# Identity and mask generated on GpSimd, low parts of k, u and q ahead of two layer-norm tiles, and three small reorderings in a fused attention and FFN block

**Trace summary.** One profiled execution on the slowest core, in us unless ns is written; L12 is line 12 of the kernel. 1 busy time (PEld: TensorE's weight loads), 2 busy tenths in 40 slices (PEclk: granted clock), 3 DMA queues, 4 the chain that ended last, 5 costly groups with the idle time before them and its releaser, 6 DMA issues.

```text
span 323.1 us, 6968 instructions
## 1 busy us (share of the span) xinstructions
PE 311.1 (96%) x2583; PEld 245.9 (76%) x2583; DVE 216.1 (67%) x768; ACT 125.3 (39%) x201; POOL 134.1 (42%) x127
## 2 busy tenths in 40 slices
PE   8999699999999999999999999998998999999996
PEld 3876587978787787888778788776787868687885
DVE  7985468663876978387686739698785763372554
ACT  2455422416144241615425162555536175552000
POOL 0534631603243240416256245658886222595000
PEclk9999899999999999999999999999999999999999
DMA  7936681210901530091053205725611000120352
GB/s 234 325 101 104 114 173 36 67 35 3 165 6 32 114 85 6 2 155 49 23 108 88 56 3 103 161 67 121 112 69 37 0 4 0 64 67 2 112 184 97
DMA packets 15849, 26.53 MB, mean 82 GB/s; under 512 B 2324, under 2 KB 3700, under 8 KB 15816
## 3 DMA queue, kind: packets, MB, share of 16 engines
q1 hardware_dynamic: 15816, 26.08, 33.2%
HBM read 16.83 MB, written 2.10 MB: 59 GB/s over the span
## 4 chain that ended last, share of the span: by engine, by line
PE 83%; DVE 8%; DMA 2%; SPq 2%; issue 2%; ACT 1%; DVEq 0%
PE bank L702 33%; PE bank L811 19%; PE bank_pair L779 5%; PE bank_pair L590 4%; PE bank_pair L591 4%; PE bank_pair L592 4%; PE bank_pair L766 3%; PE bank_pair L730 3%; PE bank_pair L783 2%; PE bank_pair L737 2%; PE bank_pair L763 2%; DMA stack<-qsplit 2%; PE bank_pair L623 1%; PE bank L711 1%; DVE bank_pair L1113 1%
## 5 line engine op out<-in xcount | busy, mean ns | idle before, releaser
L702 PE MATMUL bank<-xsplit,w 64*128 64x512 f32 x1056 | 140.2, 395 | 0.8 <-DVE g L1097 0.8
L702 PEld LDWEIGHTS bank<-xsplit,w 64*128 64x128 f32 x1056 | 104.6, 187 | 14.0 <-issue 2.1
L1113 DVE CUSTOM_DVE_ANT_0 bank_pair<-bank_pair,mask 128x256 f32<-128x256 f32 (+1 forms) x256 | 82.8, 393 | 31.4 <-PE bank_pair L730 29.9
L1236 POOL TENSOR_SCALAR_AFFINE_SELECT p<-p 128x512 f32<-128x512 f32 (+1 forms) x48 | 38.1, 800 | 102.7 <-ACT p L951 102.4
L951 ACT ACTIVATE p<-bank_pair 128x1024 f32<-128x1024 f32 x48 | 48.4, 1026 | 51.3 <-PE bank_pair L763 50.1
L811 PE MATMUL bank<-w,xsplit 64*128 64x512 f32 x336 | 41.7, 390 | 0.3 <-PE bank L811 0.2
L1200 POOL TENSOR_TENSOR w<-raw,w 128x512 fp32r<-128x512 f32 x22 | 28.3, 1295 | 22.0 <-ACT w L864 21.9
L811 PEld LDWEIGHTS bank<-w,xsplit 64*128 64x128 f32 x336 | 32.9, 184 | 6.0 <-issue 1.5
L1113 DVE DVE_READ_ACCUMULATOR2_ANT rowmax<- 128x1 f32 x256 | 36.2, 142 | 0.0
L933 ACT ACTIVATE u_t<-bank 128x512 f32<-128x512 f32 x22 | 13.2, 599 | 49.6 <-PE bank L711 49.6
L811 PE MATMUL bank<-w,wq_s 64*128 64x512 f32 x192 | 24.8, 391 | 0.0
(11 more groups left out here) (118 smaller groups left out, 417.7 us busy)
## 6 DMA issues: line engine op xcount, KB each, us to landing
stack<-qsplit SPq DMA_DIRECT2D x48, 128.0 KB, 4.4
raw<-in_w13T SPq DMA_DIRECT2D x22, 256.0 KB, 3.2
raw<-in_w2T SPq DMA_DIRECT2D x11, 256.0 KB, 3.0
g<-in_x SPq DMA_DIRECT2D x8, 256.0 KB, 4.8
raw<-in_xT SPq DMA_DIRECT2D x8, 256.0 KB, 2.9
outT<-p SPq DMA_DIRECT2D x7, 256.0 KB, 2.2
raw<-in_wq SPq DMA_DIRECT2D x4, 256.0 KB, 4.4
stack<-mrow SPq DMA_DIRECT2D x64, 4.0 KB
```

What stands on the lines that cost most here:

```text
L702: mm = pe.matmul(bank[2 * half + w][:, :], w13[rows, t % 2, w, w_part, c * P:(c + 1) * P], x_parts(c, half)[m_part][rows], start=not strai ...
L1113: last = nc.vector.tensor_tensor_reduce(out=scores, in0=scores, in1=m, scale=1.0, scalar=-3.0e38, op0=ALU.add, op1=ALU.max, accum_out=out)
L1236: nc.gpsimd.affine_select(out=v, in_=v, compare_op=ALU.is_ge, fill=0.0, base=0, pattern=[[0, nh], [1, P]], channel_multiplier=-1).then_inc ...
```

**Old kernel.**

- median of 3 runs (lowest to highest): 322.9 us (322.8 to 324.49)
- the profiled execution's own time: 324.88 us
- its span in the profile: 323.1 us
- TensorE (PE) busy: 311.1 us (96%)
- VectorE (DVE) busy: 216.1 us (67%)
- ScalarE (ACT) busy: 125.3 us (39%)
- GpSimd (POOL) busy: 134.1 us (42%)
- chain that ended last, share of TensorE: 83%
- mean granted clock of TensorE: 0.995

**Task.**

```python
# x: (4, 256, 512); 32 heads of 16; one k and one v head shared by all query heads
xn = layernorm(x)                                  # no affine part, eps 1e-5
q = (xn @ wq).reshape(4, 256, 32, 16); k = xn @ wk; v = xn @ wv
probs = softmax(causal(q k^T / 4)); s = (probs v).reshape(4, 256, 512) @ wo
lora(x, w, a, b) = x w^T + 2 * (x a^T) b^T         # rank 16
h = silu(lora(xn, w1, A1, B1)) * lora(xn, w3, A3, B3)      # hidden 1376
g = silu(lora(h, w2, A2, B2))
return x + s * g
```

**Patch.** The identity and the mask are made by GpSimd with a memset and affine selects each, and their two DMAs and the input `consts` go. The float32r copy of the identity is made by ScalarE instead of VectorE. One of four warm-up products of 512 columns becomes one of 256. The normalisation of tiles becomes a step of its own (`xn`), and tiles 6 and 7 come after the low parts of k, u and q. SyncE issues the four moves of u's high part ahead of k's move. The last w2 product (`ba`, 5) goes from k = 6 to k = 7 of the down projection, and the split of the last wq tile from step 6 to step 3 of unit slot 1. GpSimd's split of wkv also waits for two normalised tiles.

```diff
-WARM_UP = 4
+WARM_UP = 3
...
-                if n == 1 and half == 0 and k % 2 == 0 and k // 2 + 2 <= HT // 2:
+                if n == 1 and half == 0 and k in (2, 4, 7):
                     group.append(("ba", k // 2 + 2))
...
-             ("bn", 4), ("bn", 5), ("bn", 6), ("bn", 7), ("stats", 2), ("ln", 2), ("ident",),
-             ("kcopy", 0), ("klo", 0), ("ulo", 0), ("qevict", 0), ("qevict", 1), ("vcopy", 0), ("spread", 0), ("qmove", 0)]
+             ("bn", 4), ("bn", 5), ("bn", 6), ("bn", 7), ("stats", 2), ("ln", 2),
+             ("xn", 4), ("xn", 5), ("kcopy", 0), ("klo", 0), ("ulo", 0), ("qevict", 0), ("qevict", 1),
+             ("xn", 6), ("xn", 7), ("vcopy", 0), ("spread", 0), ("qmove", 0)]
...
-            if s in (0, 1) and k == 6:
+            if (s, k) in ((0, 6), (1, 3)):
                 steps += [("w", "wq", s + 2)]
...
             def spread_keys(half):
-                sp.wait_ge(k_ready, half + 1)
-                sp.dma_start(kst[UPPER:UPPER + EXP_ROWS, cols].bitcast(F32), kst[0:EXP_ROWS, cols].bitcast(F32)
-                             ).then_inc(k_moved[half], 16)
                 sp.wait_ge(u_hi, half + 1)
                 for blk, part in ((0, 0), (1, 0), (2, 1)):
                     if part == 1:
+                        sp.wait_ge(k_ready, half + 1)
+                        sp.dma_start(kst[UPPER:UPPER + EXP_ROWS, cols].bitcast(F32),
+                                     kst[0:EXP_ROWS, cols].bitcast(F32)).then_inc(k_moved[half], 16)
                         sp.wait_ge(u_lo, half + 1)
...
-            sp.dma_start(ident[:], consts[:, 0:P]).then_inc(const_in, 16)
...
-            sp.dma_start(mask[:], consts[:, P:3 * P]).then_inc(mask_in, 16)
...
             for _ in range(WARM_UP):
                 idle(HALF)
-            pe.wait_ge(const_in, 16)
+            idle(SEQ)
+            pe.wait_ge(ident_ready, 1)
...
+            act.wait_ge(ident_ready, 1)
+            for rows in ROWS:
+                last = nc.scalar.copy(ident_r[rows, :], ident[rows, rows])
+            last.then_inc(ident_r_ready, 1)
...
-                elif kind == "ident":
-                    dve.wait_ge(const_in, 16)
-                    for rows in ROWS:
-                        last = nc.vector.tensor_copy(ident_r[rows, :], ident[rows, rows])
-                    last.then_inc(ident_ready, 1)
...
+            nc.gpsimd.memset(ident[:], 1.0).then_inc(ident_ones, 1)
+            pool.wait_ge(ident_ones, 1)
+            nc.gpsimd.affine_select(out=ident[:], in_=ident[:], compare_op=ALU.is_ge, fill=0.0, base=0,
+                                    pattern=[[1, P]], channel_multiplier=-1).then_inc(ident_upper, 1)
+            pool.wait_ge(ident_upper, 1)
+            nc.gpsimd.affine_select(out=ident[:], in_=ident[:], compare_op=ALU.is_ge, fill=0.0, base=0,
+                                    pattern=[[-1, P]], channel_multiplier=1).then_inc(ident_ready, 1)
+            nc.gpsimd.memset(mask[:], 0.0).then_inc(mask_zeros, 1)
+            pool.wait_ge(mask_zeros, 1)
+            nc.gpsimd.affine_select(out=mask[:, P:2 * P], in_=mask[:, P:2 * P], compare_op=ALU.is_ge, fill=NEG, base=0,
+                                    pattern=[[-1, P]], channel_multiplier=1).then_inc(mask_ready, 1)
...
+                    if step[1] == "wkv":
+                        pool.wait_ge(xn_ready, 2)
```

More of the change, by code:

```diff
@@ L134, in output @@
         return out
-    steps = [("bn", 0), ("bn", 1), ("stats", 0), ("ln", 0), ("bn", 2), ("bn", 3), ("w", "wkv", 0), ("xt", 0), ("xt", 1),
-             ("bridge",), ("stats", 1), ("ln", 1), ("w", "wq", 0), ("w", "wq", 1), ("head", 0, 0), ("xlo", 0), ("xlo", 1),
+    steps = [("bn", 0), ("bn", 1), ("stats", 0), ("ln", 0), ("xn", 0), ("xn", 1), ("bn", 2), ("bn", 3), ("w", "wkv", 0),
+             ("xt", 0), ("xt", 1), ("bridge",), ("stats", 1), ("ln", 1), ("xn", 2), ("xn", 3),
+             ("w", "wq", 0), ("w", "wq", 1), ("head", 0, 0), ("xlo", 0), ("xlo", 1),
              ("xt", 2), ("xt", 3), ("head", 0, 1), ("head", 1, 0), ("xlo", 2), ("xlo", 3), ("head", 1, 1),
              ("w", "w13", 0), ("w", "w13", 1), ("lora", 0), ("kv", 0), ("q", 0), ("q", 1),
-             ("bn", 4), ("bn", 5), ("bn", 6), ("bn", 7), ("stats", 2), ("ln", 2), ("ident",),
-             ("kcopy", 0), ("klo", 0), ("ulo", 0), ("qevict", 0), ("qevict", 1), ("vcopy", 0), ("spread", 0), ("qmove", 0)]
+             ("bn", 4), ("bn", 5), ("bn", 6), ("bn", 7), ("stats", 2), ("ln", 2),
+             ("xn", 4), ("xn", 5), ("kcopy", 0), ("klo", 0), ("ulo", 0), ("qevict", 0), ("qevict", 1),
+             ("xn", 6), ("xn", 7), ("vcopy", 0), ("spread", 0), ("qmove", 0)]
     for i in (0, 1, 2, 3):
@@ L226, in raw_loads, with mixed_block_kernel @@
     return loads
-def mixed_block_kernel(nc, x, xT, wq, wkv, wo, w13T, w2T, B13, lora2, consts, outT):
+def mixed_block_kernel(nc, x, xT, wq, wkv, wo, w13T, w2T, B13, lora2, outT):
     steps = plan()
@@ L289, in mixed_block_kernel @@
         y = p0[:].rearrange("p a e b q -> p (a e b q)").rearrange("p (n t) -> p n t", n=4)
-        const_in = sem("const_in")
+        ident_ones = sem("ident_ones")
+        ident_upper = sem("ident_upper")
         ident_ready = sem("ident_ready")
-        mask_in = sem("mask_in")
+        ident_r_ready = sem("ident_r_ready")
+        mask_zeros = sem("mask_zeros")
+        mask_ready = sem("mask_ready")
         b13_in = [sem(f"b13_in{i}") for i in range(len(LORA_TILES))]
@@ L744, in max_rows @@
                 if u == 0:
-                    pe.wait_ge(ident_ready, 1)
+                    pe.wait_ge(ident_r_ready, 1)
                 pe.wait_ge(m_ready, u + 1)
@@ L1012, in layernorm @@
                                                     op0=ALU.add, op1=ALU.mult))
-                for i in range(*LN_GROUPS[h]):
-                    nc.vector.tensor_scalar(xn_tile(i), x_tile(i), mv[:, i, 0:1], lnv[:, 3, i:i + 1],
-                                            ALU.subtract, ALU.mult).then_inc(xn_ready, 1)
             nc.vector.memset(u_t[:, 0, :], 0.0).then_inc(warm_ready, 1)
@@ L1031, in _ @@
                     layernorm(step[1])
-                elif kind == "ident":
-                    dve.wait_ge(const_in, 16)
-                    for rows in ROWS:
-                        last = nc.vector.tensor_copy(ident_r[rows, :], ident[rows, rows])
-                    last.then_inc(ident_ready, 1)
+                elif kind == "xn":
+                    i = step[1]
+                    nc.vector.tensor_scalar(xn_tile(i), x_tile(i), mv[:, i, 0:1], lnv[:, 3, i:i + 1],
+                                            ALU.subtract, ALU.mult).then_inc(xn_ready, 1)
                 elif kind == "xlo":
@@ L1103, in _ @@
                     if (u, k) == (0, 0):
-                        dve.wait_ge(mask_in, 16)
+                        dve.wait_ge(mask_ready, 1)
                     if k < 2:
@@ L1276 @@
     wkv = wkv.reshape(DT, P, KV_ROWS).transpose(1, 0, 2).reshape(P, DT * KV_ROWS)
-    consts = np.zeros((P, 3 * P), np.float32)
-    consts[:, 0:P] = np.eye(P)
-    consts[:, 2 * P:3 * P] = np.where(np.arange(P)[None, :] > np.arange(P)[:, None], NEG, 0.0)
     b1, b3 = (np.concatenate([padded(np.asarray(b).T, RANK, HT * P)] * 3) for b in (L0_ffn_lora_B1, L0_ffn_lora_B3))
@@ L1286 @@
         "w2T": padded(np.asarray(L0_ffn_w2).T, HT * P, DIM), "B13": B13,
-        "lora2": twice(np.concatenate([lora2] * 3)), "consts": consts,
+        "lora2": twice(np.concatenate([lora2] * 3)),
     }
@@ L1293 @@
     mixed_block_kernel(nc, ap["x"], ap["xT"], ap["wq"], ap["wkv"], ap["wo"], ap["w13T"], ap["w2T"], ap["B13"],
-                       ap["lora2"], ap["consts"], outT)
+                       ap["lora2"], outT)
     r = run_bass_kernel_spmd(nc, [arrays], core_ids=[0])
```

**Outcome.** New time over old: 0.9851, so faster.

The changed kernel took 319.51 us (median of 6 runs, 318.93 to 320.77), the kernel before 323.5 us in the same comparison (6 runs, 322.68 to 324.7): a ratio of 0.9851 with a 95% interval of 0.9815 to 0.9887. (Ratios are given as they stand on record; they need not equal the quotient of the two medians, which is 0.988 here.) The profiled executions have spans of 319.0 us and 323.1 us.

The account below looks back on a forecast made before the run. The prediction took TensorE to bound the kernel nearly everywhere, so only its idle time and clock could be won. It summed 322.9 - 2.6 - 1.7 - 0.8 + 0.2 to 317.6 us, range 315.6 to 320.2.

Parts of the forecast that it names:

- The wait at the first scores: At unit 0's first scores TensorE waits 2.6 us for the last q move; issuing it about 3.3 us earlier covers that.
- The clock: Behind the first scores granted clock is 0.73 for 3.3 us, 0.80 for 4 us; without the gap, 1.7 us less.
- The two late waits: TensorE's 0.8 us wait for g behind L1125 and 0.8 us at L766 (last w2 product); half counted, 0.8 us.
- Tiles 6 and 7: These tiles come later, behind k's, u's and q's low parts, about when TensorE wants them; 0.2 us taken back.
- The identity and the start: VectorE's chain from the x tiles still bounds the start, so the shorter warm-up and missing DMAs give nothing.

**Why the prediction was right.**

The kernel was forecast at 317.6 us within 315.6 to 320.2, and faster; it took 319.51 us against 323.5, a ratio of 0.9851 (0.9815 to 0.9887). The main cause is the new order of moves and low parts: undoing it alone in the changed kernel cost 2.4 us (321.57 against 319.13 us), 1.4 of them at full clock. Two late reorderings bring 2.0 us more by the traces. The rest of the change (identity and mask on GpSimd, casts on ScalarE, shorter warm-up) brings some 0.5 us by the trace and 1.0 by the medians, with an interval that reaches down to no gain.

**The wait at the first scores.** The prediction held that SyncE's thirteen issues, 0.6 us each, set when the last q move lands; that u's moves could be issued while k's low part was still being made; and that this would bring the last issue 3.3 us forward and cover TensorE's wait of 2.6 us. That was right: the last issue came 2.9 us earlier. With only u's moves first, the wait fell to 0.6 us; with only VectorE's order changed, it fell to 1.3. With both, 0 to 0.3 us stayed.

**What it was worth.** The prediction booked the whole 2.6 us. At full clock it was worth 1.4 us (spans of 318.5 us with the order undone and 317.1 us with it). TensorE came to its next wait for an input earlier and found the input missing: the rank-16 product needs the moves of u's second half, which start only when k and u of that half are computed and copied. It waited there 0.4 to 0.5 us, where that product did not wait at all before. The prediction looked at no input behind the first scores; that is the step that was too large.

**The clock.** The prediction took 1.7 us for the clock drop behind the wait and counted it as certain. The drop is real but not certain. The mean granted clock was 0.995 or lower in 46 of 59 executions of kernels with the whole wait of about 2.5 us (32 of 42 of the kernel before, 7 of 10 with the order undone, 7 of 10 with order and late reorderings undone). It was so in 7 of 35 executions of those in which the wait was cut or gone. A mean clock lower by 0.005 over 320 us is 1.6 us at full speed. In the profiles, a drop right behind the first scores is seen only with the whole wait (two of three, the third stayed at full clock), and in none of the six where the wait was cut or gone. Three of these six have a drop in another place instead, at 217 to 219 us: in the changed kernel the mean clock there was 0.58 over 4 us, and 18 products took 3.58 us instead of 2.06. So the profiles before and after, both with a mean clock of 0.995, hardly differ by the clock.

Nor, most likely, could these 1.7 us come off the base of the sum. The prediction subtracted all its terms from the median before, 322.9 us. That was the median of three executions, 322.80, 322.90 and 324.49 us. Where the clock is on record, the kernel before took 322.84 to 324.23 us at a clock of 0.998 or more, and 324.32 to 326.90 us at 0.995 or less. By their times, then, the two shorter executions had no drop to lose; their own clock is not on record. If so, this is the term that was mis-sized most.

The Trainium skill (TensorE: Matmul & The Clock Gate, section "What's actually happening") says that the clock gate's watch runs freely and does not start with the kernel, so that the same kernel can be caught differently from one execution to the next. The runs agree: with the order undone, three of ten executions stayed at full clock, one of them with a wait of 2.46 us in its trace, and others came down to 0.988.

**The two late waits.** The prediction counted half of them, 0.8 us. Both went in full. With the wq split and the last w2 product put back, both waits of 0.8 us returned, TensorE fell 0.97 us and 1.01 us behind, and the time was 321.27 us, where the changed kernel took 319.13 and 319.51 us in its two comparisons. At the first of them GpSimd subtracts a 128x512 tile beside a tiny VectorE operation with two inputs (128x16), which then takes 1.15 us instead of the 0.18 us that it takes with no such subtraction beside it. The Trainium skill (GPSIMD Engine Reference, section "Specifications") says that GpSimd shares its SBUF interfaces with VectorE and contends with VectorE instructions that have two SBUF inputs. The trace agrees with that.

**Tiles 6 and 7.** The prediction took back 0.2 us. The profiled execution waited 0.65 us, a second one 0.26 us (sixteen transposes in 2.23 us instead of 1.97). VectorE normalised the two tiles beside a subtraction of GpSimd and took 2.08 us, where two tiles take 1.00 us without it; that this is what TensorE waited for was not tested. With the two tiles ahead again the kernel took 318.88 us, no slower: the wait only moved to the first scores, 0.6 us.

**The identity and the start.** The prediction gave nothing for these. With all else undone, they gave a ratio of 0.9964 (0.9928 to 1.0). The first stage is as it was: its first product on a low part starts at 12.60 us before and 12.73 after. But the two casts, 0.38 us together, no longer stand ahead of k's low part, and in that run k's move started 0.5 us earlier (21.77 us against 22.27; 21.05 in another profile with the same start). That the casts are the reason is argued, not tested. How much more there is the interval doesn't settle.

So the mechanism was right, and the time fell into the range by errors in both directions, which is in part luck: too much for the wait and the clock, too little for the late waits and the start. The terms as written, 322.9 - 2.6 - 1.7 - 0.8 + 0.2, also make 318.0 us and not 317.6. At full clock the measured parts, 1.4 + 2.0 + 0.5, make 3.9 us. Directly, the executions at a clock of 0.998 or more have medians of 323.3 us (10 of the kernel before) and 319.1 us (8 of the changed kernel), 4.2 us apart. What the clock adds depends on how many executions drop: on average about 1.0 us, an estimate from 46 of 59 against 7 of 35 executions and 1.7 us for a drop.

**What to carry to other kernels.**

When a queue issues its transfers one after another, put those whose data is ready first; the last one's issue time, not its size, may be what a consumer waits for. A wait that is removed is worth its length only up to the next input that the consumer lacks: follow it on to what it needs next, and ask when that comes. A clock drop behind an idle gap is a chance, not a fixed price: read the granted clock of many executions before counting it, and check whether the time that you subtract it from had the drop at all.

**What the runs showed of the hardware that was not expected.**

An issue by SyncE of a u or q move, from SBUF to SBUF, took 0.58 to 0.62 us in the kernel before, six q moves 3.83 us in a row, and all thirteen moves 8.5 us (0.92 + 3.74 + 3.83), while the last one landed 5.2 us after its issue began. The Trainium skill (DMA: Bandwidth & Descriptors, section "Issuing engines are not separate DMA queues") calls the sequencer's time usually small beside the transfer. For a single move the trace agrees. Thirteen issues in a row add up all the same: the 8.0 us from the first issue to the last were the larger part of the path.

The same gap was followed by a clock drop in one execution and not in another. In each of the nine profiles TensorE is busy for 2.61 or 2.62 of the 4 us ahead of the scores at 217 to 222 us. A drop to 0.57 to 0.59 over the next 4 us followed in three of them (the changed kernel's first profile, and those with only u's moves first or only VectorE's order changed) and none in the other six. The kernel before, the 4 us ahead of these scores and the 4 us behind:

```profile
217.70:221.70 4.00, 2.62 (x24) 1.57 (x20) 3.79 (x7) 2.33 (x5) 2.65 (x3) 1.00 0.02 5
221.70:225.70 4.00, 4.00 (x39) 3.96 (x41) 2.78 (x15) 2.50 (x4) 3.97 (x4) 1.00 0.90 221
```

The changed kernel's first profile ahead of the same scores; the drop behind it is that of 0.58 from 217 us:

```profile
213.00:217.00 4.00, 2.62 (x24) 1.54 (x20) 3.77 (x6) 2.34 (x5) 2.63 (x3) 1.00 0.02 5
```
